# Thirteen more groups of zero products on TensorE in an eight-core macaron network

### What is the reference?

```python
x = L0_attn_x
x = x + 0.5 * _L0_ffn_ref(_layernorm(x), ...)   # top 2 of 8 experts, hidden 192
x = x + _L0_attn_ref(_layernorm(x), ...)        # Mamba: convolution, selective scan of 16 states
x = x + 0.5 * _L0_ffn_ref(_layernorm(x), ...)
x = x + 0.5 * _L1_ffn_ref(_layernorm(x), ...)   # top 2 of 8 experts, hidden 256, and a shared one
x = x + _L1_attn_ref(_layernorm(x), ...)        # FFT binding with a cumulative sum
x = x + 0.5 * _L1_ffn_ref(_layernorm(x), ...)
return x
```

### What does the change do?

There are 20 steps of `warm` instead of 14, and a new kind of step, `late`, seven of them. A `late` step is five zero products like those of `warm`, but into the bank of `flow_ps` that the next up or gate product will overwrite; it waits until that bank has been emptied. All places in `PLAN` are new, as the numbers shift and the order changes with them; below are those of the steps around the new groups. In a `prep` row the places are, in order: `ln_a` VectorE, `ln_p` GpSimd, `ln_b` VectorE and ScalarE, `ln_c` TensorE, ScalarE and VectorE, `rt_a` TensorE, ScalarE and VectorE, `rt_b` VectorE, `rt_c` TensorE and ScalarE. The first place in `pairs` is the first up product on TensorE.

```diff
-WARM_STEPS, WARM_PRODUCTS = 14, 5
+WARM_STEPS, LATE_WARM_STEPS, WARM_PRODUCTS = 20, 7, 5
...
-    "prep0": (0, 46, 1, 3, 12, 11, 10, 16, 28, 21, 35, 41, 38),
-    "prep1": (17, 44, 20, 23, 19, 29, 27, 32, 84, 39, 80, 89, 97),
...
-    "prep5": (673, 679, 677, 680, 683, 687, 682, 688, 696, 694, 697, 700, 704),
...
-    "warm": (2, 4, 5, 6, 8, 9, 26, 40, 55, 111, 134, 181, 202, 211),
...
-    "pairs": (13, 31, 18, 37, 52, 66, 30, 34, 43, 48, 57, 73, 33, 47, 51, 62, 64, 79, 58, 65, 61, 67, 69, 88,
...
+    "prep0": (3, 25, 6, 8, 11, 12, 15, 24, 36, 29, 43, 51, 53),
+    "prep1": (21, 5, 28, 30, 32, 38, 42, 44, 90, 50, 93, 104, 106),
...
+    "prep5": (683, 684, 685, 687, 694, 695, 697, 701, 707, 705, 709, 715, 718),
...
+    "warm": (0, 1, 2, 4, 7, 9, 13, 14, 16, 18, 20, 33, 39, 49, 63, 121, 140, 182, 206, 207),
...
+    "pairs": (23, 41, 27, 48, 61, 74, 40, 45, 52, 58, 68, 87, 46, 54, 57, 69, 76, 92, 65, 75, 72, 78, 85, 100,
...
+    "late_warm": (689, 690, 691, 692, 693, 698, 699),
...
     side["warm"] = [Step("warm", t=j) for j in range(WARM_STEPS)]
+    side["late_warm"] = [Step("late", t=j) for j in range(LATE_WARM_STEPS)]
...
+    q = 0
+    for s in order["pe"]:
+        q += s.kind in ("uh", "ug")
+        if s.kind == "late":
+
+            s.bank, s.bank_from = q % FLOW_BANKS, flow[q - FLOW_BANKS] if q >= FLOW_BANKS else None
...
+                elif k == "late":
+                    if s.bank_from:
+                        taken = silu_done if s.bank_from.kind == "uh" else act_done
+                        pe.wait_ge(taken, s.bank_from.b + 1)
+                    for j in range(WARM_PRODUCTS):
+                        nc.tensor.matmul(flow_ps[s.bank][:, 0:W], warm[:, 0:P], warm[:, :],
+                                         start=True, stop=True)
```

More of the change, by code:

```diff
@@ L61 @@
 XT_SETS = 4
-WARM_STEPS, WARM_PRODUCTS = 14, 5
+WARM_STEPS, LATE_WARM_STEPS, WARM_PRODUCTS = 20, 7, 5
 PLAN = {
[29 rows of a table removed]
[L96 to L99, removed]
-    "warm": (2, 4, 5, 6, 8, 9, 26, 40, 55, 111, 134, 181, 202, 211),
-    "spread": (45, 49, 53, 59, 60, 63, 68, 78, 74, 86, 81, 90, 95, 98, 113, 127, 147, 146, 149, 152, 151, 154,
[6 rows of a table removed]
-    "pairs": (13, 31, 18, 37, 52, 66, 30, 34, 43, 48, 57, 73, 33, 47, 51, 62, 64, 79, 58, 65, 61, 67, 69, 88,
[21 rows of a table removed]
[29 rows of a table added]
+    "split": (22, 10, 19, 35, 17, 31, 37, 26, 34, 60, 47, 55, 71, 64, 67, 86, 77, 82, 95, 84, 88, 117, 103,
+        114, 149, 142, 146, 178, 144, 173, 201, 174, 185, 254, 184, 205, 210, 217, 216, 225,
+        242, 268, 292, 294),
+    "setup": (170, 500, 506, 508, 515, 518),
+    "warm": (0, 1, 2, 4, 7, 9, 13, 14, 16, 18, 20, 33, 39, 49, 63, 121, 140, 182, 206, 207),
+    "spread": (56, 59, 62, 66, 70, 73, 79, 81, 91, 94, 96, 98, 109, 112, 126, 128, 152, 154, 156, 159, 161,
[6 rows of a table added]
+    "pairs": (23, 41, 27, 48, 61, 74, 40, 45, 52, 58, 68, 87, 46, 54, 57, 69, 76, 92, 65, 75, 72, 78, 85, 100,
[21 rows of a table added]
+    "late_warm": (689, 690, 691, 692, 693, 698, 699),
 }
@@ L264 @@
     "uh": ("pe", "act"), "ug": ("pe",), "ac": ("dve",), "down": ("pe",), "ye": ("act",),
-    "yt": ("pe", "dve"), "spread": ("pe", "act"), "warm": ("pe",),
+    "yt": ("pe", "dve"), "spread": ("pe", "act"), "warm": ("pe",), "late": ("pe",),
     "ln_a": ("dve",), "ln_p": ("pool",), "ln_b": ("dve", "act"), "ln_c": ("pe", "act", "dve"),
```

### What does the profiler show before the change?

One profiled execution on the slowest core, in us unless ns is written; L12 is line 12 of the kernel. 1 busy time (PEld: TensorE's weight loads), 2 busy tenths in 40 slices (PEclk: granted clock), 3 DMA queues, 4 the chain that ended last, 5 costly groups with the idle time before them and its releaser, 6 DMA issues.

```text
span 279.5 us, 4524 instructions; the slowest of 8 cores (275.2 to 279.5 us)
## 1 busy us (share of the span) xinstructions
PE 238.1 (85%) x1398; PEld 192.3 (69%) x1398; DVE 178.4 (64%) x474; ACT 160.0 (57%) x324; POOL 138.0 (49%) x124
## 2 busy tenths in 40 slices
PE   7599999934727749979989999993999999999995
PEld 5598887823304306747738899982999898879994
DVE  1566547446998889999997356344397354865331
ACT  3457566997569862978745534454634467334450
POOL 2007453959726586249720535462227606470562
PEclk9759999995895986999999999999599999999999
DMA  3864531272542422244000000000000000000001
GB/s 67 276 170 137 174 114 38 62 243 62 142 129 69 133 111 78 77 108 118 1 1 2 0 2 0 0 4 0 0 2 1 0 2 1 1 2 0 2 1 38
DMA packets 9512, 16.56 MB, mean 59 GB/s; under 512 B 1288, under 2 KB 2832, under 8 KB 9360
## 3 DMA queue, kind: packets, MB, share of 16 engines
q1 hardware_dynamic: 9488, 16.27, 19.7%
HBM read 15.94 MB, written 0.33 MB: 58 GB/s over the span
## 4 chain that ended last, share of the span: by engine, by line
PE 52%; DVE 15%; ACT 14%; issue 10%; DMA 3%; POOL 3%; SPq 1%; ACTq 0%; DVEq 0%; POOLq 0%
PE y L752 15%; PE flow L673 10%; PE flow L674 9%; PE flow L675 9%; DVE decay L1148 7%; ACT decay L975 4%; PE misc L726 3%; DVE scan L1155 3%; DMA x<-x_dram 3%; POOL val L1235 2%; ACT xn L868 1%; PE m_c L689 1%; PE misc L706 1%; ACT L975 1%; DMA bc_sb<-bc_dram 1%
## 5 line engine op out<-in xcount | busy, mean ns | idle before, releaser
L1235 POOL TENSOR_TENSOR val<-val,spread_w 128x512 f32<-128x512 f32 x56 | 71.7, 1290 | 78.2 <-ACT spread_w L890 50.1
L673 PE MATMUL flow<-xt_hi,w_hi 128*128 128x256 f32 x240 | 78.5, 327 | 4.2 <-DVE w_lo L1002 2.7
L674 PE MATMUL flow<-xt_lo,w_hi 128*128 128x256 f32 x240 | 69.7, 290 | 0.0
L675 PE MATMUL flow<-xt_hi,w_lo 128*128 128x256 f32 x240 | 69.5, 290 | 0.0
L752 PE MATMUL y<-val,w_down 128*128 128x256 f32 x240 | 60.9, 383 | 0.8 <-POOL val L1235 0.6
L1084 DVE TENSOR_TENSOR val<-val,flow 128x512 f32<-128x512 f32 x56 | 38.1, 686 | 33.5 <-PE flow L675 22.4
L673 PEld LDWEIGHTS flow<-xt_hi,w_hi 128*128 128x128 f32 x240 | 47.6, 198 | 8.3 <-DVE xt_lo L1025 5.4
L674 PEld LDWEIGHTS flow<-xt_lo,w_hi 128*128 128x128 f32 x240 | 47.7, 199 | 0.6 <-issue 0.2
L752 PEld LDWEIGHTS y<-val,w_down 128*128 128x128 f32 x240 | 42.0, 190 | 8.1 <-POOL val L1235 2.2
L675 PEld LDWEIGHTS flow<-xt_hi,w_lo 128*128 128x128 f32 x240 | 47.4, 198 | 0.0
L898 ACT ACTIVATE val<-flow 128x512 f32<-128x512 f32 x60 | 35.0, 597 | 21.2 <-PE flow L675 13.5
(11 more groups left out here) (150 smaller groups left out, 293.0 us busy)
## 6 DMA issues: line engine op xcount, KB each, us to landing
bc_sb<-bc_dram SPq DMA_DIRECT2D x32, 256.0 KB, 3.4
stage<-split_dram SPq DMA_DIRECT2D x15, 256.0 KB, 4.8
w_down<-down_dram SPq DMA_DIRECT2D x1, 1152.0 KB, 7.9
w_down<-down_dram SPq DMA_DIRECT2D x1, 768.0 KB, 10.3
sel<-sel_dram SPq DMA_DIRECT2D x1, 288.0 KB, 8.4
stage<-split_dram SPq DMA_DIRECT2D x1, 264.0 KB, 5.9
proj<-proj_dram SPq DMA_DIRECT2D x1, 257.5 KB, 3.4
x<-x_dram SPq DMA_DIRECT2D x2, 128.0 KB, 5.0
```

What stands on the lines that cost most here:

```text
L673: nc.tensor.matmul(out, w[0], xs[0], start=True, stop=False)
L674: nc.tensor.matmul(out, w[0], xs[1], start=False, stop=False)
L675: return nc.tensor.matmul(out, w[1], xs[0], start=False, stop=True)
L1235: tt(v, v, spread_of(s), ALU.mult).then_inc(cb_pool, 1)
```

### How long did it take before?

| | |
|---|---|
| time, median of 3 runs | 282.53 us (281.77 to 303.14) |
| profiled execution: its own time | 281.25 us |
| its span on the slowest core | 279.5 us (cores: 275.2 to 279.5) |
| TensorE matmul busy | 238.1 us (85%) |
| VectorE busy | 178.4 us (64%) |
| ScalarE busy | 160.0 us (57%) |
| GpSimd busy | 138.0 us (49%) |
| mean granted TensorE clock, by core | 0.926 to 0.945 |

### What did the forecast say?

The prediction took TensorE to bound the kernel from the late stretch on. Its terms, 3.0 us late and 2.7 us early, took 5.7 us off fast runs at about 282.1 us, giving 276.4 us, between 272.5 and 280.5.

### Faster or slower?

The kernel now needs 1.2% less time.

The changed kernel takes 279.15 us (median of 19 runs, 278.24 to 283.17) against 282.6 us before in the same comparison: a ratio of 0.9877, 95% interval 0.9853 to 0.9901. That is 3.5 us faster, where 5.7 us were forecast.

The account below looks back on a forecast made before the run.

Parts of the forecast that it names:

- late term: Around the sixth call's norm: full clock instead of 0.55 over 7.40 us; 3.3 us to give, 3.0 taken.
- early term: Around the experts' first products: full clock instead of 0.51 over 10.40 us; 5.1 us on paper, 2.7 taken.
- A group of five zero products takes 0.47 us: Cost of each new group on TensorE at full clock, read from the first groups of products, 22.70 to 23.17 us.
- The late groups fit into the gaps and cost nothing: Sixth call's norm: five groups (2.35 us) fit in 3.40 us idle, two (0.94 us) in 1.02, delaying next to nothing.
- The late stretch gives 3.0 us: TensorE after the sixth call's norm: 7.40 x 0.45 = 3.3 us to give, as TensorE bounds the kernel there; 3.0 taken.
- The early stretch gives 2.7 us: TensorE early: 2.7 us taken of 5.1, as ScalarE delays the second span's transposes and VectorE paces the following scan.
- the 5.1 us on paper: Early stretch: 10.40 us x 0.49, the clock loss on TensorE before waits for ScalarE and VectorE are allowed for.
- The early groups fit into 2.69 us of idle time: Before the experts' first product: five of six groups, 2.35 us, fit TensorE's 2.69 us wait for the first split weights.
- The clock stays at 2.4 GHz over both stretches: Early and after the sixth call's norm: TensorE keeps full clock, where it was granted 0.51 and 0.55 before.
- The new order can move a microsecond or two either way: Whole kernel: the static order is renumbered, which can shift the time by a microsecond or two, faster or slower.
- The strongest way to be slower, that the clock would be low while the zero products run: Both places: at 0.94 us a group the new products delay the path by 2.0 + 1.3 + 0.9 us, to 286.3 us.

### Why the direction was right and the size too large

The main cause of the 3.5 us is TensorE's clock at two places, and both sets of zero products hold it: six groups early, around the first products of the experts, and seven late, around the norm of the sixth call. With the new order of steps alone and neither set the kernel took 1.0029 of the time before; with the early groups added 0.9948, with the late ones 0.9941, with both 0.9877. The forecast named this mechanism, and 279.15 us lies inside its range of 272.5 to 280.5 us, which is 8 us wide; but it promised 5.7 us and 3.5 came. By the times of the slowest core its late term was 0.75 us too large and its early term 0.65, and the new order, which its sum put at nothing, took 0.8; of these three the traces bear out the first two.

*A group of five zero products takes 0.47 us:* too little. After the change the 25 early ones took 2.65 us (7.43 to 10.08 us on the slowest core), 0.53 us a group and not 2.35 us in all, and the five late groups took 2.73 of the 3.40 us of idle time.

*The late groups fit into the gaps and cost nothing:* right. On the core read for it, the way from the fifth call's last transposes to the sixth call's first up product is 5.29 us before and after.

*The late stretch gives 3.0 us:* too much; it gives 1.9 us. The forecast took 45% of the 7.40 us at a granted clock of 0.55, 3.3 us, and hardly less, as though TensorE alone bounded the kernel from there on and nearly all of the lost clock came back as time. On core 2, from which it was read, the stretch from the first up product to the routing shrank by 2.4 us, from 7.41 to 5.03, and the end came 1.9 us sooner. Two neighbouring passes of the kernel before, at half clock, in TensorE's timeline:

```profile
200.00 0.41 PE L673 MATMUL flow<-xt_hi,w_hi 128*128 128x256 f32 x1
200.21 0.41 PE L674 MATMUL flow<-xt_lo,w_hi 128*128 128x256 f32 x1
```

and the timeline after, at full clock:

```profile
195.26 0.28 PE L681 MATMUL flow<-xt_hi,w_hi 128*128 128x256 f32 x1
195.38 0.28 PE L682 MATMUL flow<-xt_lo,w_hi 128*128 128x256 f32 x1
195.50 0.28 PE L683 MATMUL flow<-xt_hi,w_lo 128*128 128x256 f32 x1
195.99 0.39 PE L681 MATMUL flow<-xt_hi,w_hi 128*128 128x256 f32 x1 [0.22 <-ACT val L913]
...
204.92 0.36 PE L681 MATMUL flow<-xt_hi,w_hi 128*128 128x256 f32 x1 [0.26 <-DVE val L1099]
```

A pass starts every 0.21 us at half clock and every 0.12 at full clock, which would give 44% of the 6.85 us that TensorE ran slowly, 3.0 us. But at 195.50 the next start comes only after 0.49 us: TensorE has caught up with ScalarE, which has yet to empty the bank. ScalarE's timeline over the same time:

```profile
192.21 1.28 ACT L999 ACT_TABLE_LOAD   x1
193.50 0.53 ACT L999 ACTIVATE attn<-attn 128x390 f32<-128x390 f32 x1
194.05 1.28 ACT L913 ACT_TABLE_LOAD   x1
195.34 0.60 ACT L913 ACTIVATE val<-flow 128x512 f32<-128x512 f32 x1
```

Two table loads of 1.28 us (the Trainium skill, page "ScalarE: Activation LUTs", section "What ACT_TABLE_LOAD costs", states about 1283 ns; the trace agrees) put the first emptying at 195.34. This wait and a smaller one at the routing cost about 0.5 us. The gain then stays at 2.4 us until the sixty-first pass of the call's up and gate products, at 204.92, which waits for VectorE as it did not before and costs another 0.4: this pass starts 12.22 us after the call's first one instead of 14.15, 1.9 us sooner, and so the kernel ends, counted from the fifth call's last transposes (87.47 us instead of 89.41; on all eight cores 87.5 to 87.8 instead of 89.1 to 89.8). By the times of the slowest core the late set is worth 2.0 to 2.5 us, by the median of all cores 1.9 to 2.0.

*The early stretch gives 2.7 us:* too much for the kernel, though not for the core it was read from; 1.8 to 2.3 us by the times of the slowest core, 1.7 to 1.8 by the median of all cores. One reason of the forecast for taking only half of the 5.1 us on paper held: on core 2 the second span's transposes started at 13.06 us, before at 13.14. But it read one core, the slowest, with a clock of 0.51 over 10.40 us. Of the other seven cores before, one had 1.00 in that window, one 0.84 and five 0.70 to 0.76, so most had about half as much to win. On core 2 the first call ended at 37.1 us before and at 34.1 after; in the median core at 35.0 and 33.7, in the slowest of each profile at 37.1 and 36.0.

*The early groups fit into 2.69 us of idle time:* right on the core it was read from, wrong on others. On that core the split weights were ready late: 2.69 us was the longest idle time of the eight cores before, and the shortest was 1.64. On three of eight cores after the change the weights were ready 0.6 to 1.0 us before the 25 products were through, and the first up product waited for these.

*The clock stays at 2.4 GHz over both stretches:* right for the late one on all eight cores; early, one core of eight fell again, after an idle time of 1.22 us, while core 2 kept full clock after 1.27 us.

*The new order can move a microsecond or two either way:* by itself it measured +0.8 us, which is not clear of zero (0.9981 to 1.0077). In its profile one core of eight fell to half clock at the fourth call's norm and took 46.2 us from the first to the last scan of the second span, where the others took 43.2 to 44.1. With the late groups alone two cores fell there, in the changed kernel one, with the early groups alone and in the kernel before none, in one profile each. That the order is the reason is not shown: in 7 of 25 runs of the kernel before, too, a core took over 4 us more than the median core, as in 7 of 19 of the changed kernel, and no such run of the kernel before was profiled.

Together, with the middle of each pair: +0.8 - 2.05 - 2.25 = -3.5 us. That this is the whole change is arithmetic, as both pairs come from the same four kernels, and no test of the terms.

*The strongest way to be slower, that the clock would be low while the zero products run:* it did not happen in the changed kernel's late stretch, but it does exist. With only the two late groups behind the sixth norm's transposes, four cores of eight started the first up product 0.31 to 1.02 us late; on the one that was 0.64 us late the ten products took 2.17 us instead of 1.26. In the changed kernel core 7, whose clock fell early, ran the ten zero products behind the second span's transposes in 2.34 us.

### What carries over to other kernels?

A stretch of matmuls at half clock right behind an idle wait of TensorE can be bought back with products that nobody reads, if they fit into the wait and go to a bank that is free; here seven groups gave 2.4 us in their stretch, of which 1.9 reached the end, and cost nothing. If the clock falls before they run, they take longer and delay the work behind them, here by up to 1.02 us. Size such a gain by the start-to-start time of the products at both clocks, and then look which engine empties their banks, as the faster TensorE may catch up with it. Read the stretch on every core before you price it: the slowest core of one profile shows the worst draw, not the usual one.

### What did the runs show of the hardware?

That the clock is granted differently after the same work was not expected. With only the five late groups ahead of the sixth norm's transposes all eight cores ran the same instructions with idle times of 0.67 and 1.02 us there, and six kept full clock while two fell; with only the two groups behind the transposes and 3.40 us of idle time two kept it and six fell. The idle time alone does not decide it. The Trainium skill, page "TensorE: Matmul & The Clock Gate", Part 1, "What's actually happening", states that the chip watches activity in a window that runs freely and does not start with the kernel; the disagreement between cores fits that, but no run here moved a core against such a window, so it is not shown.
